# Two-layer graph kernel: the turned one-hots of the second layer come from ScalarE and a broadcast load instead of TensorE transposes and copies

## What was changed

TensorE no longer transposes the one-hots. SyncE loads, for every quad, the table's sources as rows and broadcasts them to all 128 lanes (`load_src`, 256 KB written in SBUF, two buffers in turn). ScalarE computes |source - (lane + 1)| into PSUM (`distance`), and then relu(1 - that) into `hotT` (`hot_of_src`), which is one where the source is that of the lane and zero elsewhere. The copies of the transposes are gone, and `sums` waits for `hot` itself. Beside this the waits of the first layer on values held in registers now go through `wait_positive`, which takes the maximum of the value and zero into a register, waits on it and issues a no-operation; the last pass of the second layer is bounded in the same way. Two hunks of the first layer that only exchange such a wait are left out below.

```diff
@@ -70,6 +70,13 @@
     def sem(name):
         return ctx.enter_context(nc.semaphore(name))
 
+    def wait_positive(engine, semaphore, value):
+
+        with engine.register() as bounded:
+            engine.reg_alu(bounded, value, 0, ALU.max)
+            engine.wait_ge(semaphore, bounded)
+            engine.nop(nofuse=True)
+
     def loads(engine, ap, most, least=0):
 
         return nc.values_load_multi_w_load_instructions(
@@ -465,12 +472,12 @@
 
                     nc.vector.tensor_scalar(more_rel[:, :], dst_c[:, ds(i * BODY + k * SPAN, SPAN)], base[:, ds(b, 1)], None,
                                             ALU.subtract).then_inc(more_rel_set, 1)
-                    v.wait_ge(more_rel_set, more + b + 1)
+                    wait_positive(v, more_rel_set, more + b + 1)
                     one_hots(more_hot[:, :, :], more_rel[:, :]).then_inc(more_ready, 1)
 
                 def add_more(b, more):
 
-                    v.wait_ge(more_done, more + b + 1)
+                    wait_positive(v, more_done, more + b + 1)
                     nc.vector.tensor_tensor(acc[:, ds(b, 1), 0:D], acc[:, ds(b, 1), 0:D],
                                             ps_more[:, 0:D].unsqueeze(1), ALU.add).then_inc(more_acc, 1)
 
...
@@ -836,7 +843,7 @@
                         pe.wait_ge(rows_in[k], (i + 1) * (16 * SPAN))
                         with pe.If(hi > lo):
                             with pe.Fori(lo, hi) as b:
-                                pe.wait_ge(more_ready, more + b + 2)
+                                wait_positive(pe, more_ready, more + b + 2)
                                 pe.nop(nofuse=True)
                                 sums(ps_more, k, more_hot, more_done)
                         pe.wait_ge(hot_ready[k], i + 2)
@@ -1264,20 +1271,23 @@
             hot = flat_x[:, GROUP * 2 * D:GROUP * 3 * D].rearrange("p (u k d) -> p u k d", u=QUADS, k=QUAD)
             hotT, prod = (by_tile[:, n * 2 * QUAD * P:(n + 1) * 2 * QUAD * P].rearrange("p (s k d) -> p s k d", s=2, k=QUAD) for n in range(2))
             from_low = weights[:, 0:QUAD * P]
+            from_src = [weights[:, QUAD * P:2 * QUAD * P], flat_x[:, GROUP * 3 * D:GROUP * 3 * D + QUAD * P]]
+            minus_lane = sb4("minus_lane", [P, 1])
             lanes = sb4("window_lanes", [P, WINDOWS])
             hot_low = sb4("hot_low", [P, WINDOWS, QUAD * P])
             att = sb4("att", [P, 2, QUAD * HEADS])
             attc = sb4("attc", [P, 2, QUAD * HEADS])
             msg = sb4("msg", [P, QUADS, QUAD, MSG])
-            ps_hT = ps4("ps_hT", [P, QUAD, P])
+            ps_off = ps4("ps_off", [P, QUAD * P])
             ps_kv = ps4("ps_kv", [P, 2, 2 * D])
             ps_q = [ps4(f"ps_q{k}", [P, QUAD, D]) for k in range(2)]
             ps_m = [[ps4(f"ps_m{k}{g}", [P, 2, 256]) for g in range(2)] for k in range(2)]
 
             per_quad = lambda name, quads=QUADS: [sem(f"kv_{name}{u}") for u in range(quads)]
-            idx_set, rows_in, hot_ready, turned, hotT_ready, q_ready = (
-                per_quad("idx_set", QUADS - 1), per_quad("rows_in", QUADS - 1), per_quad("hot_ready"), per_quad("turned"), per_quad("hotT_ready"),
+            idx_set, rows_in, hot_ready, hotT_ready, q_ready = (
+                per_quad("idx_set", QUADS - 1), per_quad("rows_in", QUADS - 1), per_quad("hot_ready"), per_quad("hotT_ready"),
                 per_quad("q_ready"))
+            src_in, off_made, lane_set = [sem(f"kv_src_in{n}") for n in range(2)], sem("kv_off_made"), sem("kv_lane_set")
             prod_done, clip_done, w_ready, msg_ready, sum_done, acc_done = (
                 per_quad("prod_done"), per_quad("clip_done"), per_quad("w_ready"), per_quad("msg_ready"),
                 per_quad("sum_done"), per_quad("acc_done"))
@@ -1301,6 +1311,22 @@
                 rows_of_quad = tile_tab[ds(ST + i * QUAD, QUAD), P:2 * P]
                 engine.dma_start(from_low.rearrange("p (k d) -> p k d", k=QUAD),
                                  rows_of_quad.unsqueeze(0).to_broadcast([P, QUAD, P])).then_inc(low_in, 16)
+
+            @block.sync
+            def _(sp):
+                def load_src(i, u):
+
+                    sp.wait_ge(off_made, i * QUADS + u + 1)
+                    first = i * FETCHED + u * QUAD if u < QUADS - 1 else ST + i * QUAD
+                    sp.dma_start(from_src[u % 2].rearrange("p (k d) -> p k d", k=QUAD),
+                                 tile_tab[ds(first, QUAD), 0:P].unsqueeze(0).to_broadcast([P, QUAD, P])).then_inc(src_in[u % 2], 16)
+
+                passes = passes_of(mybir.EngineType.SP)
+                with sp.Fori(0, passes) as i:
+                    for u in range(QUADS):
+                        load_src(i, u)
+                for u in range(QUADS - 1):
+                    load_src(passes, u)
 
             @block.gpsimd
             def _(pool):
@@ -1410,6 +1436,7 @@
                         one_hot(i if u < 2 else i + 1, (u + 2) % QUADS)
                         tile_sums(3)
 
+                nc.vector.tensor_scalar(minus_lane[:, :], lane[:, :], -1.0, -1.0, ALU.mult, ALU.add).then_inc(lane_set, 1)
                 then(nc.vector.tensor_scalar(lanes[:, :], iota[:, 0:WINDOWS], float(P), lane[:, :], ALU.mult, ALU.add))
                 v.wait_ge(low_in, 16)
                 for w in range(WINDOWS):
@@ -1422,7 +1449,9 @@
                     passes = passes_of(mybir.EngineType.DVE)
                     with v.Fori(1, passes) as i:
                         run_pass(i, True)
-                end = loads(mybir.EngineType.DVE, passes_tab[0:1, 1:2], PASSES - 1)[0]
+                last_pass = v.alloc_register()
+                v.reg_alu(last_pass, loads(mybir.EngineType.DVE, passes_tab[0:1, 1:2], PASSES - 1)[0], 0, ALU.max)
+                end = v.snap(last_pass, min_val=0, max_val=PASSES - 1)
                 buckets = of_pass(mybir.EngineType.DVE, end + 1, slice(0, 2 * QUAD))
                 values(end, QUADS - 1)
                 for k in range(QUAD):
@@ -1436,8 +1465,7 @@
 
             @block.scalar
             def _(act):
-                for u in range(QUADS):
-                    act.sem_inc(hotT_ready[u], 1)
+                act.sem_inc(off_made, 2)
 
                 def set_idx(i, u):
 
@@ -1449,14 +1477,24 @@
                     act.wait_ge(msg_ready[QUADS - 1], i + 1)
                     nc.scalar.activation(rows[:, QUADS - 1, half * 2:half * 2 + 2, :], ps_kv[:, :, :], ACT.Copy).then_inc(filled, 1)
 
-                def copy_turned(i, u):
-                    act.wait_ge(turned[u], i + 1)
-
+                def distance(i, u):
+
+                    act.wait_ge(src_in[u % 2], i * (16 * QUADS // 2) + 16 * (u // 2 + 1))
+                    if u > 0:
+                        act.wait_ge(hotT_ready[u - 1], i + 1)
+                    elif not (isinstance(i, int) and i == 0):
+                        act.wait_ge(hotT_ready[QUADS - 1], i)
+                    nc.scalar.activation(ps_off[:, :], from_src[u % 2], ACT.Abs, bias=minus_lane[:, :]).then_inc(off_made, 1)
+
+                def hot_of_src(i, u):
+
+                    act.wait_ge(off_made, i * QUADS + u + 3)
                     if u >= 2:
                         act.wait_ge(q_ready[u - 2], i + 1)
-                    elif begun_q:
+                    elif not (isinstance(i, int) and i == 0):
                         act.wait_ge(q_ready[u + 2], i)
-                    nc.scalar.activation(hotT[:, u % 2, :, :], ps_hT[:, :, :], ACT.Copy).then_inc(hotT_ready[u], 1)
+                    nc.scalar.activation(hotT[:, u % 2, :, :], ps_off[:, :].rearrange("p (k d) -> p k d", k=QUAD), ACT.Relu,
+                                         bias=1.0, scale=-1.0).then_inc(hotT_ready[u], 1)
 
                 load_low(act, 0)
                 for u in range(QUADS - 1):
@@ -1465,15 +1503,15 @@
                 nc.scalar.activation(warm[:, :], ones[:, 0:1], ACT.Exp)
                 act.wait_ge(hot_low_ready, 1)
                 load_low(act, 1)
-                begun_q = False
-                copy_turned(0, 0)
-                copy_turned(0, 1)
+                act.wait_ge(lane_set, 1)
+                for u in range(2):
+                    distance(0, u)
+                    hot_of_src(0, u)
+                distance(0, 2)
                 copy_filled(0, 0)
-                begun_q = True
                 with act.Fori(0, passes_of(mybir.EngineType.Activation)) as i:
                     for u in range(QUADS):
-                        if u > 0:
-                            copy_turned(i if u < QUADS - 1 else i + 1, (u + 1) % QUADS)
+                        hot_of_src(i if u < 2 else i + 1, (u + 2) % QUADS)
                         if u == 2:
                             copy_filled(i, 1)
 
@@ -1482,29 +1520,19 @@
                         act.wait_ge(acc_done[u], i + 1)
                         nc.scalar.activation(msg[:, u, :, D:MSG], attc[:, u % 2, :].rearrange("p (t h) -> p t h", h=HEADS),
```

(25 more changed lines are left out.)

## The program it belongs to

```python
edge_index = stack([src, dst])
h = maximum(layernorm(x), 0);  x = x + graph_convolution(h, edge_index)   # first layer
h = maximum(layernorm(x), 0);  x = x + attention(h, edge_index)           # second layer

def attention(node_embeds, edge_index):        # 8 heads of 16
    rows, cols = edge_index                    # rows = sources, cols = destinations
    q = (node_embeds[rows] @ Wq.T + bq).reshape(-1, 8, 16)
    k = (node_embeds[cols] @ Wk.T + bk).reshape(-1, 8, 16)
    v = (node_embeds[cols] @ Wv.T + bv).reshape(-1, 8, 16)
    att = einsum('ehd,ehd->eh', q, k) / sqrt(16)
    exp_att = exp(clip(att, -10, 10))
    att_sum = segment_sum(exp_att, rows)
    weighted_v = (exp_att / (att_sum[rows] + 1e-8))[..., None] * v
    out = segment_sum(weighted_v, rows) + node_embeds
    return layernorm(out) * gamma + beta
```

## The kernel as it stood

| what | value |
|---|---|
| median time of three runs | 3023.04 us |
| span of the profiled execution | 2933.4 us |
| its own time | not among the three timed runs; only its span is given |
| TensorE (PE) busy | 1928.0 us, 66% |
| VectorE (DVE) busy | 1877.1 us, 64% |
| ScalarE (ACT) busy | 1134.3 us, 39% |
| GpSimd (POOL) busy | 1551.6 us, 53% |
| all DMA | 184.52 MB, mean 63 GB/s |
| first layer: matmuls `ps_more<-rows,more_hot` | x768, in groups of 8 |

### Profiler output for the unedited kernel

How to read it: one execution, slowest core, us unless ns; L and a number is a source line. 1 busy time by engine, 2 the same in 40 slices (tenths; PEclk the granted TensorE clock), 3 DMA queues, 4 the chain that set the end, 5 groups by cost and what they waited for, 6 DMA issues and landing times. The chain is left out here.

```text
span 2933.4 us, 44454 instructions
## 1 busy us (share of the span) xinstructions
PE 1928.0 (66%) x11165; PEld 1544.6 (53%) x11166; DVE 1877.1 (64%) x5088; ACT 1134.3 (39%) x3135; POOL 1551.6 (53%) x1594
## 2 busy tenths in 40 slices
PE   5324347666767756677685777767777777777772
PEld 4323334444444434445465676666666676666662
DVE  9858876555655745555584666666666666666666
ACT  8524356555655645656562121111121122111123
POOL 0266656656656556566244555555455455555454
PEclk7766668778878878788897889898888888889886
DMA  3211111111111111111034222222222222223222
GB/s 105 62 43 43 46 38 44 43 41 43 40 38 43 40 39 40 37 45 43 22 121 113 80 82 75 75 75 79 75 82 80 77 82 77 81 77 88 78 76 47
DMA packets 114287, 184.52 MB, mean 63 GB/s; under 512 B 29293, under 2 KB 75373, under 8 KB 114133
## 3 DMA queue, kind: packets, MB, share of 16 engines
q0 software_dynamic: 61136, 147.00, 18.5%
q1 hardware_dynamic: 22501, 22.03, 2.4%
q10 hardware_dynamic: 30624, 15.21, 2.1%
HBM read 165.51 MB, written 18.62 MB: 63 GB/s over the span
## 5 line engine op out<-in xcount | busy, mean ns | idle before, releaser
L296 POOL DMA_INDIRECT rows<-y_tab,idx x832 | 793.6, 954 | 566.9 <-issue 303.3
L1314 POOL DMA_INDIRECT x<-kv_tab,kv_idx x672 | 685.8, 1021 | 628.9 <-DVE msg L1366 416.2
L1534 PE MATMUL ps_kv<-kv_s,hot_low 128*128 x1362 | 384.0, 420 | 173.6 <-DVE hot_low L1338 77.2
L773 ACT ACTIVATE sort_v<-sort_t,staged,minus 128x128 f16<-128x128 f16 x914 | 360.7, 480 | 314.5 <-remote 272.4
L865 PE MATMUL ps_sort<-sort_hi,sort_v 128*128 128x496 f16 x1662 | 408.0, 397 | 107.6 <-issue 105.7
L1459 ACT ACTIVATE by_tile<-ps_hT 128x512 f32<-128x512 f32 x226 | 134.9, 597 | 872.9 <-remote 420.1
L612 DVE TENSOR_SCALAR sort_v<-iota_h,staged 128x128 f16<-128x128 f16 x748 | 244.1, 326 | 354.2 <-remote 304.2
L823 PE MATMUL ps_sum<-rows,hot 128*128 128x128 f32 x1664 | 284.3, 326 | 237.3 <-issue 121.6
L823 PEld LDWEIGHTS ps_sum<-rows,hot 128*128 128x128 f32 x1664 | 263.8, 238 | 258.2 <-issue 162.0
L1534 PEld LDWEIGHTS ps_kv<-kv_s,hot_low 128*128 128x128 f32 x1362 | 266.6, 209 | 223.9 <-issue 193.2
L1348 DVE TENSOR_TENSOR by_tile<-ps_q,x 128x512 f32<-128x512 f32 x224 | 154.7, 691 | 339.7 <-remote 183.0
(11 more groups left out here) (289 smaller groups left out, 2198.2 us busy)
## 6 DMA issues: line engine op xcount, KB each, us to landing
weights<-tile_tab ACTq DMA_DIRECT2D x58, 256.0 KB
rows<-y_tab,idx POOLq DMA_INDIRECT x832
x<-kv_tab,kv_idx POOLq DMA_INDIRECT x672
kv_tab<-kv_s SPq DMA_DIRECT2D x12, 512.0 KB
x<-x_in SPq DMA_DIRECT2D x1, 3328.0 KB, 13.4
out<-x SPq DMA_DIRECT2D x12, 256.0 KB
out<-h POOLq DMA_DIRECT2D x12, 256.0 KB, 7.3
by_slot<-tile_tab SPq DMA_DIRECT2D x1, 1452.0 KB, 13.1
```

Source lines behind the costliest of these rows:

```text
L296: pool.indirect_dma_start(out=rows[:, k * SPAN + n, :], out_offset=None, in_=y_tab, in_offset=bass.IndirectOffsetOnAxis(ap=idx[:, k, n:n + ...
L773: last = nc.scalar.activation(to[:, k % 2, m, :], sort_t[:, k % 2, m, :], ACT.Relu, bias=staged[:, v, c:c + 1], scale=minus[:, v, c:c + 1])
L1314: pool.indirect_dma_start(out=rows[:, u, k, :], out_offset=None, in_=kv_tab, in_offset=bass.IndirectOffsetOnAxis(ap=idx[:, u, k:k + 1], ax ...
L1534: last = nc.tensor.matmul(ps_kv[:, k % 2, :], hot_low[:, w, k * P:(k + 1) * P], kv_s[:, ds(low + w, 1), :], start=w == 0, stop=w == WINDOW ...
```

## Expected

It took TensorE to limit the second layer's loop at the lower clock, with VectorE taking over at the full clock. 64 us gained less 8 us gave 56 us, so 3023 becomes 2967 us, range 2890 to 3045.

## Timing with the edit

New time over old: 0.9752, so faster.

Four runs of the changed kernel took 2938.71 to 2947.24 us, with a median of 2940.57 us; four of the kernel before took 2998.31 to 3029.83 us, with a median of 3018.76 us. The ratio is 0.9752, with a 95% interval of 0.9712 to 0.9793: the change makes the kernel faster by 2.5%.

What follows compares the result with a forecast made beforehand.

Steps and rivals of the forecast that it cites:

- relieving TensorE of the transposes: Second layer's edge loop: 144.8 us of transposes leave TensorE, of which 37 us and 27 us count, 64 us gained.
- longer waits in the first layer: First layer: 96 extra groups with about four longer waits each, 26 us at most, 8 us put on the path.
- the transposes at the lower clock in full: Second layer's loop: about a quarter of the transposes run at the lower clock, where TensorE is full; 37 us gained.
- a quarter of the rest: Second layer's loop at full clock: of the other 108 us, 27 us gained, as nearly full VectorE becomes the limit.
- A stretch of 4 us: Second layer's loop at the full clock: TensorE busy 4.00 us and VectorE 3.71, read as both nearly full.
- ScalarE and the loads: Second layer: ScalarE's some 0.6 us more a quad fits its idle time; loads add about 1 MB a pass, asked early.
- The prediction's way to a slower kernel: Second layer: late loads stall ScalarE about 1 us a pass, TensorE gets the lower clock more often; about 3050 us, chance of slower 0.16.

Runs made afterwards that it cites:

- the second trace of the changed kernel: The changed kernel measured again, with only the three waits of SyncE after its loop bounded at zero from below: 2889.46 us, ratio 0.9892 to the kernel before.

## Looking back

### Why the direction came out as predicted, and which steps were wrong

The prediction was a gain of 56 us, to 2967 us: 64 us from relieving TensorE of the transposes, less 8 us for longer waits in the first layer. The time was 2940.57 us, within the range of 2890 to 3045 us, and faster as forecast, with a gain of 78 us. The parts were weighed in later measurements with a kernel before of 2914 to 2923 us, where the whole gain was 30 us. There the direction and the size of the largest term are confirmed, but the sum is not: it was nearly twice too large. The forecast lies between the two gains, and the further 48 us of the first measurement have no explanation here, so that the total came near is in part luck. The ratios below are to the kernel before that ran beside each:

| kernel | median us | ratio to before |
|---|---|---|
| before, with the bounded waits alone | 2928.1 | 1.0024 |
| changed | 2889.46 | 0.9892 |
| changed, transposes put back ahead of the expansion | 2949.56 | 1.0110 |
| changed, transposes put back ahead of the message sums | 2948.5 | 1.0117 |
| changed, small matmuls in their place | 2942.76 | 1.0029 |
| changed, no-operations in their place | 2896.81 | 0.9946 |
| changed, loads left out | 2884.55 | 0.9885 |
| changed, ScalarE's distance cut to 8 columns | 2896.28 | 0.9929 |
| changed, VectorE's one-hots cut to a quarter | 2946.85 | 1.0083 |

**The main cause.** The kernel is faster because TensorE no longer does the sixteen transposes of a pass. With them put back, unread, beside everything else that the change brings, the kernel took 2949.56 us against 2889.46 us, 60 us more, and 59 us more with them at another place in TensorE's order (ratios 1.0110 and 1.0117 against 0.9892). Without that relief the change would be a loss of 1.1%.

**The relief of TensorE, predicted at 64 us, measured at 60 us.** The size was right, the reasoning behind it only in part. The prediction took the transposes at the lower clock in full and a quarter of the rest, because VectorE would be the limit at the full clock. That step failed. With VectorE's one-hots cut to a quarter, 87 us less work, the kernel didn't get faster but 57 us slower. In the changed kernel TensorE is busy 68% and VectorE 64% of the loop, and VectorE's wait ahead of the products is longer than it was, 383 us against 315 us. A stretch of 4 us in which both were nearly full was taken for the rule of the loop; over the loop neither engine is full. That the round of waits between them sets the pace is the reading that is left; no run took it apart. So the agreement of 64 and 60 us is partly luck: the quarter that was to come back at the full clock had a wrong reason.

What the transposes cost per microsecond isn't settled. Small matmuls of 52 us in place of 145 us of transposes gave 2942.76 us (1.0029, 0.9975 to 1.0083), and as many no-operations gave 2896.81 us (0.9946, 0.991 to 0.9982). A better guide than the time of what was added is TensorE's whole busy time in each trace. It was 1837.9 us in the changed kernel; the transposes put back at either place raised it by 74 and 94 us, the small matmuls by 79 us and the no-operations by 6 us, for medians 60, 59, 53 and 7 us longer. These are single traces, and the intervals are half a per cent to either side. And it isn't a rule for every change: the kernel with a quarter of VectorE's one-hots had 16 us more of it and took 57 us more.

**The first layer, predicted to give back 8 us.** The bounded waits alone took 8.2 us more (1.0024, 0.999 to 1.0058). That fits, and so would no cost at all. In the traces the gather loop of the first layer lasted 1297 to 1329 us in kernels whose first layer is the same, so no single trace can show 8 us there.

**ScalarE and the loads, predicted to stay off the path.** Neither run found a cost. Without the loads the ratio was 0.9885 (0.9831 to 0.9939) and with ScalarE's distance cut to 8 columns 0.9929 (0.989 to 0.9967), against 0.9892. The share of DMA rose from 0.28 to 0.48 at no cost that could be measured; for the loads the intervals leave room for some 20 us.

**A cost that the sum lacked.** With the transposes put back, the changed kernel was still slower than the one with the bounded waits alone, by 21 us (1.011, 1.006 to 1.0161, against 1.0024, 0.999 to 1.0058). The prediction put everything that replaces the transposes at nothing. The runs without the loads and with a short distance found no such cost, though the loads alone could still hide it. The order of waits changed too, and the transposes put back don't stand where they stood; no run took these apart, so the cause of the 21 us is open. The gain of 30 us is 60 us less these 21 and the 8 us of the waits. That is no test of the sum, since all three are differences of the same four medians.

**The slower side.** The prediction's way to a slower kernel was late loads, of which the run without loads shows no cost, together with a lower granted clock, which did come. In the loop the clock fell from 0.88 to 0.86 as TensorE's busy share fell from 75 to 68%. The three groups of matmuls that stayed took 28.6 us more, 22 us of it the fills, which went from 420 to 443 ns. Not all of that is shown to be the clock's doing: with the transposes put back, at 0.87, the message sums between 1640 and 2840 us went back from 316 to 304 and 305 ns, but the fills stayed at 443 and 436 ns, where the kernel with the bounded waits alone had 425. The fall of the clock is in the direction that the Trainium skill gives in TensorE: Matmul & The Clock Gate, in Part 1: The HAM clock gate: the lower clock, 1.2 GHz, is the default, and activity releases the 2.4 GHz. The traces agree, with 0.86 against 0.88 before and 0.87 with the transposes put back.

**What stays open.** In the first measurement the gain was 78 us, of which the parts above make 30. Both kernels were slower there than in the later measurements, before by about 99 us and changed by 51 us. The two traces show loops of 1277.5 and 1270.4 us, 7 us apart, because the profiled execution of the kernel before, with a span of 2933.4 us, was faster than its timed runs of 2998 to 3030 us. No trace was taken of one of those. What made the kernel before slower in those four runs, and with it the further 48 us, is not explained.

### What to carry to other kernels

When two engines wait for each other in a loop and neither is full, the busy time of what is taken off one says little of the gain: 145 us of transposes off TensorE gave 60, 87 us off VectorE lost 57, and 94 us off ScalarE gave nothing. So put the work back, unread, at the same place and at another one, and believe that difference rather than the sum of the rows. And compare kernels by runs made side by side: the same two kernels differed by 2.5% in one place and 1.1% in another, and in the traces of the first place the changed kernel's span was 7 us the longer.

### What was not expected of the hardware

In many passes the engines but GpSimd pause together for 3 to 8 us, before the change and after: between 1640 and 2840 us, some 53 passes, VectorE is idle for more than 3 us at a stretch 32 times in the changed kernel and 38 times in the kernel before, counted in their timelines. The longest of these pauses aren't what the transposes cost: those over 4 us sum to 162 us in the second trace of the changed kernel and to 159 us with the transposes put back ahead of the expansion, although its loop is 45 us longer. Here is the timeline of the changed kernel in such a pause, cut to TensorE's matmuls and to the two operations that wait:

```profile
2295.30 1.54 PE L1539 MATMUL ps_q<-q,by_tile 128*128 x8
...
2296.68 1.09 PE L1550 MATMUL ps_m<-msg,x 128*128 128x136 f32 x8
...
2297.61 1.46 PE L1563 MATMUL ps_kv<-kv_s,hot_low 128*128 x6
...
2298.90 1.05 PE L1539 MATMUL ps_q<-q,by_tile 128*128 x8
...
2301.42 0.60 ACT L1496 ACTIVATE by_tile<-ps_off 128x512 f32<-128x512 f32 x1 [7.08 <-remote]
2301.43 0.69 DVE L1374 TENSOR_TENSOR by_tile<-ps_q,x 128x512 f32<-128x512 f32 x1 [6.45 <-remote]
```

Both operations wait for the expansion whose last matmul ends, by the trace, at 2296.84 us; both start 4.6 us later, within 10 ns of each other, though TensorE has three more groups on record in between. The Trainium skill says in Perfetto Trace Analysis, in the summary of the profiler's window for each engine, that TensorE's ends are estimates and the passing on of semaphores isn't in the record; no trace here shows what lies between. 4.6 us is far more than at the expansions just before, where the product starts 0.1 to 0.2 us after the matmul's end.

In the kernel with the small matmuls the pause has a clearer face. TensorE's timeline there:

```profile
1710.96 1.19 PE L1555 MATMUL ps_m<-msg,x 128*128 128x136 f32 x8
1711.99 0.38 PE L1568 MATMUL ps_kv<-kv_s,hot_low 128*128 x1
1713.10 0.38 PE L1568 MATMUL ps_kv<-kv_s,hot_low 128*128 x1 [0.73 <-issue]
1714.54 0.38 PE L1568 MATMUL ps_kv<-kv_s,hot_low 128*128 x1 [1.06 <-issue]
1715.27 0.38 PE L1568 MATMUL ps_kv<-kv_s,hot_low 128*128 x1 [0.36 <-issue]
1715.97 0.47 PE L1568 MATMUL ps_kv<-kv_s,hot_low 128*128 x1 [0.33 <-issue]
1716.70 0.38 PE L1568 MATMUL ps_kv<-kv_s,hot_low 128*128 x1 [0.25 <-issue]
1717.40 2.07 PE L1542 MATMUL ps_q<-q,by_tile 128*128 x8 [0.33 <-issue]
```

The fill's matmuls come singly, 0.7 to 1.4 us apart, with nothing to wait for ("issue"). The same happens from the same fill on at 1759.83, 1855.32 and 1903.16 us, two or four passes apart. That looks like a sequencer short of instructions. The Trainium skill, in Runtime: NRT & Kernel Launch, section Instruction fetch mechanics, has a rule that would make it: a taken branch to code outside the part at hand has to fetch it before execution goes on. TensorE's loop branches back once a pass. No run here moved the loop or changed its length alone by enough to show it, and thirty-two no-operations a pass left the loop at 1252.2 us, so it remains a reading of the trace, and why it shows only in some passes is open.
